# A graph layer: the second part's sorting moved between the first part's additions, the last part in finer pairs

**Trace summary.** How to read it: one execution, slowest core, us unless ns; L and a number is a source line. 1 busy time by engine, 2 the same in 40 slices (tenths; PEclk the granted TensorE clock), 3 DMA queues, 4 the chain that set the end, 5 groups by cost and what they waited for, 6 DMA issues and landing times. The chain is left out here.

```text
span 971.1 us, 22454 instructions
## 1 busy us (share of the span) xinstructions
PE 830.6 (86%) x4937; PEld 693.2 (71%) x4939; DVE 577.1 (59%) x1873; ACT 664.8 (68%) x1857; POOL 542.7 (56%) x574
## 2 busy tenths in 40 slices
PE   2955877998799989998879998764999999999892
PEld 2744655875587767886657886753999999999782
DVE  6988986998499876885344444784223332222194
ACT  1727779999988889886997997631655555555561
POOL 1547777777677677776776771322455555555200
PEclk9977999999899999999997999555999999999997
DMA  7633333333233233332333773923233334333391
GB/s 244 226 115 100 98 99 105 99 103 106 83 97 105 89 107 106 101 93 84 108 104 93 254 240 94 313 96 136 82 108 106 110 104 110 103 110 104 93 308 67
DMA packets 72748, 121.50 MB, mean 125 GB/s; under 512 B 12923, under 2 KB 50959, under 8 KB 72623
## 3 DMA queue, kind: packets, MB, share of 16 engines
q0 software_dynamic: 26160, 71.47, 23.7%
q1 hardware_dynamic: 45629, 47.60, 15.9%
q10 hardware_dynamic: 834, 1.00, 0.3%
HBM read 98.60 MB, written 21.42 MB: 124 GB/s over the span
## 5 line engine op out<-in xcount | busy, mean ns | idle before, releaser
L376 POOL DMA_INDIRECT w_all<-h_table,w_all x392 | 386.4, 986 | 150.1 <-issue 108.4
L943 PE MATMUL bank<-w_all,spread 128*128 x1268 | 327.2, 399 | 37.7 <-ACT spread L451 23.2
L943 PEld LDWEIGHTS bank<-w_all,spread 128*128 128x128 f32 x1268 | 237.1, 196 | 100.8 <-issue 71.9
L451 ACT ACTIVATE spread<-spread,w_all 128x128 f32<-128x128 f32 x634 | 274.1, 479 | 0.2
L448 ACT ACTIVATE spread<-node_numbers,w_all 128x128 f32 x634 | 216.4, 388 | 49.0 <-PE bank L943 37.9
L640 DVE TENSOR_TENSOR nodes<-nodes,bank 128x256 f32 x317 | 132.6, 418 | 89.4 <-PE bank L943 62.9
L1168 ACT ACTIVATE tile_work<-bank,b_columns 128x128 f32<-128x128 f32 x256 | 73.3, 368 | 112.2 <-PE bank L1281 101.8
L1268 PEld LDWEIGHTS bank<-tile_work,w_now 128*128 128x128 f32 x1024 | 125.9, 194 | 3.5 <-issue 0.3
L1268 PE MATMUL bank<-tile_work,w_now 128*128 128x128 f32 x1024 | 126.4, 277 | 0.2 <-issue 0.2
L1115 POOL DMA_INDIRECT expert_out<-tile_work,put_row x64 | 62.4, 976 | 106.5 <-DVE tile_work L1461 103.3
L1281 PE MATMUL bank<-w_all,tile_work 128*128 x512 | 120.8, 379 | 0.0
(11 more groups left out here) (215 smaller groups left out, 866.7 us busy)
## 6 DMA issues: line engine op xcount, KB each, us to landing
w_all<-in_L_ffn_w_dram SPq DMA_DIRECT2D x32, 512.0 KB, 8.7
b_now<-in_L_ffn_b_dram SPq DMA_DIRECT2D x64, 128.0 KB, 2.9
h_table<-w_all SPq DMA_DIRECT2D x25, 256.0 KB, 2.2
w_all<-h_table,w_all POOLq DMA_INDIRECT x392
w_all<-expert_out SPq DMA_DIRECT2D x24, 256.0 KB, 4.2
z_rows<-normed_nodes POOLq DMA_DIRECT2D x25, 128.0 KB, 4.9
out_dram<-w_all SPq DMA_DIRECT2D x24, 128.0 KB, 3.0
nodes<-in_x_dram SPq DMA_DIRECT2D x4, 640.0 KB, 7.5
```

Source lines behind the costliest of these rows:

```text
L376: G.indirect_dma_start(m.fetched[:, g_all % RING, h, :], None, m.h_table, bass.IndirectOffsetOnAxis(ap=index[:, k % 2, g, h:h + 1], axis=0 ...
L451: A.activation(to(n), to(n), ACT.Relu, scale=field(2, h), bias=field(1, h)).then_inc(s["spread_made"], 1)
L943: last = T.matmul(pair_tile[J % 3], spread[:, (HALVES[J] - 2 + h) % (2 * RSP), :], m.fetched[:, bass.ds(at, 1), h, :].rearrange("p a d -> ...
```

**Timings so far.**

- time, median of 3 runs: 974.35 us (969.54 to 974.38)
- the profiled execution: 973.03 us, span 971.1 us
- busy: PE, ScalarE, VectorE, GpSimd: 830.6, 664.8, 577.1, 542.7 us
- pairs' matmuls (L943), first to last: 80.0 to 604.3 us
- first gather: 62.98 us
- gathers (L376): 392, 986 ns each, 386.4 us busy
- pairs' additions (L640): 317, 418 ns each

**Task.**

```python
xn = _layernorm(x)
h = xn @ weight_l                          # 3125 x 256
msgs = edge_weight[:, None] * h[dst]       # 50000 x 256
agg = segment_sum(msgs, src, 3125)         # added up by src
x = x + agg + bias_l + xn @ weight_r + bias_r + mix(xn)   # mix: attention without softmax
x = x + ffn(_layernorm(x))                 # top 2 of 16 experts
```

**Modification.** Sorting of the second part is taken out of the work before the first pair and becomes pieces of the first part's window (18 pieces more in the first 40% of its steps, and two encodings in the rest). Preparing the attention's weights moves to steps 30 and 40 of the pairs. The edges' three arrays are loaded as 112 and 13 rows. Placements of the first table are called after nodes' tiles 15, 20 and 23. The last part is `FINE`: a pair is now 128 slots and a bucket, with one matmul and one spread matrix for each; it has 122 such pairs in place of 73 with two halves each. Mixing additions come every third step.

```diff
-FINE = (0, 0, 0, 0, 0)
+EVEN, REST = slice(0, EP - EP % 16), slice(EP - EP % 16, EP)
+FINE = (0, 0, 0, 0, 1)
...
+PREPARE = 30
-MIX_FIRST, MIX_EVERY, MIX_LATE = FOLD + 10 * LAST_SLOW, 2, 3
+MIX_FIRST, MIX_EVERY, MIX_LATE = FOLD + 10 * LAST_SLOW, 3, 4
...
 def table_pieces(k):
-    return 3 * (PARTS[k + 1] // HB) + 3 + (COUNT_STEPS if k + 2 < PN else 0)
+    return 3 * (PARTS[k + 1] // HB) + 3 + (COUNT_STEPS if k + 2 < PN else 0) + (SORT_STEPS + 2 if k == 0 else 0)
 def due_pieces(k, j):
-    first, rest = table_pieces(k), SORT_STEPS - COUNT_STEPS if k + 2 < PN else 0
+    first, rest = table_pieces(k), SORT_STEPS - COUNT_STEPS + (2 if k == 0 else 0) if k + 2 < PN else 0
...
 (SyncE; ScalarE loads edge_weight in the same two pieces)
-            for to, of in ((src_i, m.src), (dst_i, m.dst)):
-                sp.dma_start(to[e, :], of.rearrange("(p t) -> p t", p=EP)).then_inc(s["edges"], 16)
+            for rows_in in (EVEN, REST):
+                for to, of in ((src_i, m.src), (dst_i, m.dst)):
+                    sp.dma_start(to[rows_in, :], of.rearrange("(p t) -> p t", p=EP)[rows_in, :]).then_inc(s["edges"], 16)
...
 (ScalarE: the three copies leave the stretch before the first spread)
+                if J == PREPARE + 2:
+                    act.wait_ge(s["prepared"], 1)
+                    A.copy(wkv[:, 0, :], m.bank[4][:, :]).then_inc(s["prep_read"], 1)
+                    A.copy(wkv[:, 1, :], m.bank[5][:, :]).then_inc(s["prep_read"], 1)
+                if J == PREPARE + 12:
+                    act.wait_ge(s["prepared"], 2)
+                    A.copy(woT[:, :, :], m.bank[4][:, :].rearrange("p (c d) -> p c d", c=DC)).then_inc(s["prep_read"], 1)
...
 (VectorE)
+            def sort_rest(k):
+                order_part(k)
+                yield
+                pair_numbers(k)
+                numbered_at[k] = now
+                yield
+                yield from slots_of(k)
+                yield
+                keep_rows(k)
+                yield
+
             def window_work(k):
+                if k == 0:
+                    yield from count_part(1)
+                    counted_at[1] = now
+                    yield
+                    for part in range(2):
+                        at, half = COL0[1], PARTS[1] // 2
+                        encode(slice(at + part * half, at + half if part == 0 else at + PARTS[1]))
+                        yield
+                    yield from sort_rest(1)
...
+                if k == 0:
+                    for x in (2, 3):
+                        encode(slice(COL0[x], COL0[x + 1] if x == 2 else EC))
+                        yield
...
             pair_numbers(0)
             for _ in read_table(0):
                 pass
-            encode(slice(COL0[1], EC))
             keep_rows(0)
-            for _ in count_part(1):
-                pass
-            order_part(1)
-            pair_numbers(1)
-            for _ in slots_of(1):
-                pass
-            keep_rows(1)
...
 (PE)
-                if t + 1 in (15, 20):
-                    place(0, (15, 20).index(t + 1), 0, HB)
+                if t + 1 in (15, 20, 23):
+                    place(0, (15, 20, 23).index(t + 1), 0, HB)
...
-            sum_counts(1)
-            (the 16 matmuls on wk, wv and the 4 transposes of wo, and turn_rows(1), stood here)
...
+                    if J == PREPARE:
+                        prepare_kv()
+                    if J == PREPARE + 10:
+                        turn_wo()
+                    if J == KV_AT[0]:
                         pe.wait_ge(s["prep_read"], 3)
```

More of the change, by code:

```diff
@@ L306, in _ @@
         def _(sp):
-            for to, of in ((src_i, m.src), (dst_i, m.dst)):
-                sp.dma_start(to[e, :], of.rearrange("(p t) -> p t", p=EP)).then_inc(s["edges"], 16)
+            for rows_in in (EVEN, REST):
+                for to, of in ((src_i, m.src), (dst_i, m.dst)):
+                    sp.dma_start(to[rows_in, :], of.rearrange("(p t) -> p t", p=EP)[rows_in, :]).then_inc(s["edges"], 16)
             sp.wait_ge(s["cleared"], 1)
-            sp.wait_ge(s["edges"], 48)
+            sp.wait_ge(s["edges"], 96)
             for g in range(TI):
@@ L381, in _ @@
             A = nc.scalar
-            act.dma_start(ew_i.bitcast(F32)[e, :], m.ew.rearrange("(p t) -> p t", p=EP)).then_inc(s["edges"], 16)
+            for rows_in in (EVEN, REST):
+                act.dma_start(ew_i.bitcast(F32)[rows_in, :], m.ew.rearrange("(p t) -> p t", p=EP)[rows_in, :]).then_inc(s["edges"], 16)
             act.dma_start(packed.bitcast(F32), m.consts[:, K_END:K_END + H_END // 2]).then_inc(s["packed"], 16)
             act.dma_start(m.C[:, :], m.consts[:, 0:K_MAIN]).then_inc(s["consts"], 16)
-            act.wait_ge(s["edges"], 48)
+            act.wait_ge(s["edges"], 96)
             act.dma_start(wl[:, :, :], chunked(m.wl)).then_inc(s["wl_loaded"], 16)
@@ L411, in _ @@
             copy_h(NT - 1)
[L412 to L415, removed]
             numbers_of = [act.alloc_register(f"{what}{u}") for what in ("spread_bucket", "group") for u in range(8)]
@@ L708, in window_work @@
                     yield
+                if k == 0:
+                    for x in (2, 3):
+                        encode(slice(COL0[x], COL0[x + 1] if x == 2 else EC))
+                        yield
                 if k + 2 < PN:
[L710 to L718, removed]
+                    yield from sort_rest(k + 2)
             now = -1
@@ L727, in _ @@
             c.link(V.memset(eps_x[:, :], EPS))
-            dve.wait_ge(s["edges"], 48)
+            dve.wait_ge(s["edges"], 96)
             c.link(V.tensor_scalar(u_i[e, :], src_i[e, :], 7, None, ALU.logical_shift_right))
@@ L868, in _, with prepare_kv, turn_wo @@
                     project(t - 1)
-                if t + 1 in (15, 20):
-                    place(0, (15, 20).index(t + 1), 0, HB)
+                if t + 1 in (15, 20, 23):
+                    place(0, (15, 20, 23).index(t + 1), 0, HB)
             project(NT - 1)
-            for q in range(2, PARTS[0] // HB):
+            for q in range(3, PARTS[0] // HB):
                 place(0, q, 0, HB)
             turn_rows(0)
-            sum_counts(1)
[L877 to L884, removed]
-                for x in range(DC):
[L886 to L889, removed]
+            def prepare_kv():
+                pe.wait_ge(s["w_loaded"], w_total)
+                pe.wait_ge(s["h_ready"], 2 * NT)
+                for x in range(DC):
+                    for half, w in enumerate((wk_sb, wv_sb)):
+                        for h in range(DC):
+                            last = T.matmul(m.bank[4 + x][:, half * D + h * P:half * D + (h + 1) * P],
+                                            w[:, h, x * P:(x + 1) * P], center, start=True, stop=True)
+                last.then_inc(s["prepared"], 1)
+            def turn_wo():
+                pe.wait_ge(s["prep_read"], 2)
+                for o in range(DC):
+                    for x in range(DC):
+                        last = T.transpose(m.bank[4][:, x * D + o * P:x * D + (o + 1) * P],
+                                           wo_sb[:, o, x * P:(x + 1) * P], m.ident)
+                last.then_inc(s["prepared"], 1)
             def keys(i):
@@ L949, in _ @@
                     J = J0[k] + j
-                    if J == 2:
+                    add_pair(k, j)
+                    if J == PREPARE:
[3 more added lines that the diff above has]
+                    if J == KV_AT[0]:
                         pe.wait_ge(s["prep_read"], 3)
-                    add_pair(k, j)
                     for q in range(PARTS[k + 1] // HB) if k + 1 < PN else ():
@@ L957, in _ @@
                             place(k + 1, q, HB // 2, HB)
[L958 to L961, removed]
+                    for q in range(1, PN):
+                        if J == counted_at[q] + 1:
+                            sum_counts(q)
+                        if J == numbered_at[q] + 1:
+                            turn_rows(q)
                     if J in KEYS:
```

**Effect.** About level: a run takes 0.5% more time than it did.

The changed kernel takes 976.58 us (median of 19 runs, 973.94 to 980.42); the kernel before, beside it, 971.9 us (19 runs). The ratio is 1.005, 95% interval 1.0036 to 1.0064: about 5 us slower, where 4.5 us less was forecast. The time lies at the far edge of the stated range, 959 to 977 us. The profiled execution took 976.58 us, span 974.7 us.

The account below looks back on a forecast made before the run. VectorE was taken to bound until the second part's table is read, then ScalarE and PE, with VectorE replacing ScalarE in the last part. Savings of 2.5 us (start) and 2 us (last part) made 4.5 us: 969.5 us, range 959 to 977.

Parts of the forecast that it names:

- the limit moves to VectorE: Last part: 146 halves become 122, additions grow from 73 to 122, so ScalarE's limit turns into VectorE's.
- strongest way to the slower side: VectorE waits for PE's placements in each of seven shows, and additions hold the last part: 979 us; slower chance 0.10.
- the last part's sum of 105 us: Last part: 122 additions at 0.63 us and 25 mixing additions, 77 + 18 = 95 us; with the fold near 105 us.
- the 2 us counted as won from it: Last part: of the 12 us PE busy time to be saved, 2 us were counted as gain.
- the 12 us that PE was to save: Last part: with 146 halves becoming 122, PE loses about 12 us of busy time.
- the earlier first pairs bring next to nothing: Edge stage: pairs start some 13 us earlier, but the same VectorE work precedes the second table; almost nothing counted.
- the net of the start, forecast at 2.5 us: Start: about 3 us from even load pieces, most of a 2.7 us placement wait, less about 3 us added later.
- 3 us were forecast: Later half of the first part: three ScalarE copies (1.8 us), PE preparation and two more encodings, about 3 us together.

**Why the prediction was wrong.**

**The main cause.** The last part was cut from 73 pairs of 256 slots into 122 pairs of 128. That takes 24 spread matrices and matmul halves away, but each pair is one addition on VectorE, and an addition waits for the one before, since the program has it wait: 0.42 us plus 0.20 to 0.24 us. With 25 mixing additions in the same chain there are 147 links in place of 98. The last part grew from 107.1 to 112.6 us, and with nothing but the fine last part put into the old kernel, the kernel took 978.1 us beside 970.7 us (ratio 1.0068). With the last part's additions cut to 64 of 256 columns (0.22 us each) the changed kernel fell by 8 us, to a ratio of 0.9969; the same cut in the coarse last part gained nothing (0.9989 beside 0.998). So the chain of additions holds the fine part, and not the coarse one. No kernel without the wait itself was run.

**Right: the limit moves to VectorE.** The prediction said that ScalarE's limit would turn into VectorE's and priced a link at 0.63 us. In the traces links stand mostly 0.62 to 0.70 us apart. It also named this as half of its strongest way to the slower side, at 979 us, with a chance of 0.10 only. The other half, VectorE waiting for PE's placements ahead of the second table, did not come: in 62 to 121 us its shows waited 0.9 us for them.

**The step that failed: the last part's sum of 105 us, and the 2 us counted as won from it.** The sum was 95 us of links and 10 us for the fold of the keys and values, as if VectorE never stood for PE. The part came to 112.6 us. By stretch, at the prediction's own prices (0.63 us a pair, 0.73 us a mixing addition, 10 us for the fold):

| stretch | links | priced | measured |
|---|---|---|---|
| to the first mixing addition | 32 pairs, the fold | 30.2 us | 35.5 us |
| first to last mixing addition | 24 x (3 pairs and a mixing addition) | 62.9 us | 62.8 us |
| the rest | 18 pairs, a mixing addition | 12.1 us | 14.4 us |

So 5.3 and 2.3 us are missing outside the mixing stretch, and there VectorE waits for PE. Its waits in 495 to 532 us and in 594.5 to 608 us (total us, times, longest us):

```profile
DVE nodes L646 <- PE bank L955: 8.3, 11, 1.7
DVE nodes L646 <- PE bank L955: 4.8, 13, 0.9
```

Less 0.21 us each, which the price of a link holds already, these are 6.0 and 2.1 us. The mixing stretch came out right by luck. A cycle was priced at 2.62 us, but the bare chain is 2.42 us, 4.8 us less over 24 cycles: 0.31 us was charged behind a mixing addition and the full 0.21 us ahead of it, where the trace has 0.24 and 0.10 us. Two things left out ate this up. Every eighth addition, for which VectorE first reads eight numbers, comes 0.54 in place of 0.20 us after the one before, 9 times, 3.0 us. The other 1.7 us are waits for PE.

The 2 us don't follow from the sum either. It gave 105 us beside "about 104 us" for the part as it was, which is no gain. The part had taken 107.1 us, so in place of 2 us won, 5.5 us were lost (6.6 us by the timed run of that edit alone). Nor did the 12 us that PE was to save show up: PE's busy time on the last part's pairs went from 73.0 to 73.7 us, and with additions cut to 64 columns in both forms the fine last part takes 104.7 us and the coarse one 105.1 us. The fine form is 7.0 us shorter there in the mixing stretch (57.5 beside 64.5 us), and 6.6 us longer ahead of it and behind it.

**Where the waits remain.** Around the fold, where VectorE is away from the pairs, three tiles now hold half as much work for PE. This is argued from the timeline and was not tried by itself. The changed kernel's PE there:

```profile
507.36 1.34 PE L955 MATMUL bank<-w_all,spread 128*128 x4 [1.55 <-DVE nodes L646]
512.92 2.92 PE L955 MATMUL bank<-w_all,spread 128*128 x6 [4.23 <-DVE nodes L646]
```

PE stood 4.2 us in one piece, where before its waits for VectorE were 2.6 us in all of the last part. The stretch up to the first mixing addition grew by 3.3 us; additions of 64 columns took 2.3 us off it. After the last mixing addition the fine pairs run at 0.7 us each with PE and VectorE close together, and there additions of 64 columns took off only 0.4 us of 14.4. That stretch holds more than before, 18 pairs of one half for 7 pairs of two.

**Rival causes that fell.** PE's time: with half of the mixing products left out, PE was 87% busy in place of 97%, and the last part fell by 1.0 us of 112.6. Too few tiles: with six in place of three from the second mixing step on, 1.2 us less in the mixing stretch and 1.2 us less behind it, and the kernel stayed at 1.004. The moved sorting or the loads in pieces: with the last part alone made coarse again the kernel is at 0.998 (0.9961 to 1.0), no slower than before.

**Right: the earlier first pairs bring next to nothing.** The prediction said that the same VectorE work still stood ahead of the second table. The first pair's matmul moved from 80.0 to 61.6 us, the second table from 125.4 to 120.5 us. The 4.9 us are the start's own: the edges landed at 5.8 in place of 8.9 us, and the wait of 2.7 us for a placement is gone, 5.8 us together. For the loads the Trainium skill, page "DMA: Bandwidth & Descriptors", section "Why a DMA increments its semaphore by 16 and not by 1", has a rule: a transfer runs on the largest number of engines up to 16 that divides the slowest dimension of both sides, here the rows, which would be 5 for 125 rows and 16 for 112. The trace's 3.1 us fit it; the number of engines isn't shown here.

**Short by a little: the net of the start, forecast at 2.5 us.** The timed run of all but the last part gives about 2 us (0.998), its interval reaches 0. The traces show none of it left where the second part's window opens: 162.6 to 164.0 us in the six kernels with the new start, 162.8 and 163.3 us in the two without. In the profiled run the later half of the first part gives 4.4 of the 4.9 us back: from the table to the second part's window it takes 42.3 us, 37.9 us before, where 3 us were forecast. All six traces with the new start have 42.2 to 42.7 us there. The changed kernel's timeline of VectorE shows what was moved there:

```profile
122.35 0.42 DVE L646 TENSOR_TENSOR nodes<-nodes,bank 128x256 f32 x1
122.69 0.20 DVE L575 TENSOR_SCALAR w_all<-w_all 125x90 int32<-125x90 int32 x1
...
125.68 0.42 DVE L646 TENSOR_TENSOR nodes<-nodes,bank 128x256 f32 x1 [0.30 <-DVE w_all L586]
126.31 0.42 DVE L646 TENSOR_TENSOR nodes<-nodes,bank 128x256 f32 x1 [0.21 <-DVE nodes L646]
126.65 0.30 DVE L575 TENSOR_SCALAR w_all<-w_all 125x190 int32<-125x190 int32 x1
...
130.28 0.42 DVE L646 TENSOR_TENSOR nodes<-nodes,bank 128x256 f32 x1 [0.30 <-PE bank L960]
```

The two encodings take 2.9 and 3.6 us between two additions, and PE waits 2.2 us in one piece for an addition there. That they, and not the weights' preparation, give the time back is read from the trace and wasn't tried alone.

**What to carry to other kernels.**

When work is cut finer, count what is paid once per piece on every engine, and above all an accumulation in which each step waits for the one before: its price is the instruction plus the wait, here 0.63 us, not its busy time, and what is read once in eight pieces is paid in the chain too. Add the chain up by stretch, with what stands ahead of it and behind it. Where such a sum comes out level with the present time, as here, it holds no gain, and every wait that it leaves out is a loss. A test that shortens the suspected link and a control that shortens it in the old form say more than busy shares: PE was 97% busy in the mixing stretch, and half of its mixing products left out gained only 1 us.

**What the runs showed of the hardware.**

Kernels whose instructions are the same up to the last part reached its keys matmul at 492.4, 495.1, 496.3 and 497.3 us in their profiled executions, and the kernel before and the one with only its last part changed at 498.7 and 493.7 us. So a shift of up to 5 us between two traces at that place says nothing. Within the last part, the stretch to the first mixing addition took 35.5, 35.9 and 36.9 us in three kernels that are the same up to there but for one mixing product, so 1 us says nothing either; the 5.5 and 7.9 us within the last part, and the timed ratios, do.

An addition that waits for the addition before starts 0.62 to 0.63 us after it; other work without such a wait starts 0.33 us after it, before the addition's 0.42 us are over (122.35 and 122.69 above). The wait costs 0.3 us beside an instruction of 0.42 us. The addition for which VectorE first reads eight bucket numbers starts 0.96 us after the one before (601.01 and 601.97 us in the kernel with six tiles).
